# Layer 1 self-attention: probabilities normalised on GpSimd before the product, values held stationary on TensorE

### What does this kernel compute?

```python
def _L1_attn_ref(x, Wq, bq, Wk, bk, Wv, bv, Wo, bo, gamma, beta):
    q = jnp.einsum('bsd,dhk->bshk', x, Wq) + bq
    k = jnp.einsum('bsd,dhk->bshk', x, Wk) + bk
    v = jnp.einsum('bsd,dhk->bshk', x, Wv) + bv
    scores = jnp.einsum('bqhk,bshk->bhqs', q, k) * scale        # 1 / 8
    attn = jax.nn.softmax(scores, axis=-1)
    ctx = jnp.einsum('bhqs,bshk->bqhk', attn, v)
    y = x + jnp.einsum('bqhk,hkd->bqd', ctx, Wo) + bo
    ...                                                         # layer norm of y
x = x + _L1_attn_ref(_layernorm(x, axis=-1), ...)
```

### What was edited?

The exponentials are summed by VectorE, which takes the reciprocal; GpSimd multiplies the probabilities by it in place, before they are transposed. Their buffer goes from two to four. V loses its column of ones and becomes the stationary operand, the transposed probabilities the moving one, so that the product comes out as heads by tokens, two heads on the two halves of the partitions of one bank. The normalisation after the product and the transposes of the output are gone; ScalarE copies the product straight to the projection's operand. Scores run four steps ahead in place of three, and inverse_sum two.

```diff
-        V1 = BIG[:, 8192:12352].rearrange("p (n s h d) -> p n s h d", n=2, s=2, h=H)
-        PH1 = BIG[:, 12352:14400].rearrange("p (n t) -> p n t", n=2)
+        V1 = BIG[:, 8192:12288].rearrange("p (n s h d) -> p n s h d", n=2, s=2, h=H)
+        PH1 = [BIG[:, 12288:13312], BIG[:, 13312:14336]] + [QK[:, 4 + 2 * n:6 + 2 * n, :].rearrange("p a t -> p (a t)") for n in range(2)]
...
# GpSimd
-                    pool.memset(V1[:, :, :, :, 64:65], 1.0).then_inc(setup_pool, 1)
                     ln_root(p, 0)
-                    for it in range(GROUPS - 1):
-                        ln_root(p, it + 1)
-                        root(p, it, 0)
+                    for m in range(GROUPS * HALVES):
+                        it, e = m // HALVES, m % HALVES
+                        if e == 3 and it:
+                            root(p, it - 1, 0)
+                        if e == 1 and it:
+                            ln_root(p, it)
+                        pool.wait_ge(inverse_ready.sem, inverse_ready.at(p, 0, m))
+                        pool.tensor_tensor(tile(PH1[m % 4], 8), tile(PH1[m % 4], 8), last(RD[:, 8 * (m % 4):8 * (m % 4) + 8], P), ALU.mult
+                                           ).then_inc(scaled.sem, 1)
                     root(p, GROUPS - 1, 0)
...
# TensorE
-                        pe.wait_ge(exp_ready.sem, exp_ready.at(p, 0, m))
+                        pe.wait_ge(scaled.sem, scaled.at(p, 0, m))
...
-                def product(m, r):
+                def product(m):
...
                     for x in range(4):
-                        mm = pe.matmul(dst[:, x * 65:(x + 1) * 65], PT[:, m % 2, r, tok(x)], V1[:, pair % 2, s, 8 * h + 2 * x + r, :],
-                                       start=True, stop=True)
+                        for r in range(2):
+                            mm = pe.matmul(dst[64 * r:64 * r + 64, tok(x)], V1[:, pair % 2, s, 8 * h + 2 * x + r, :], PT[:, m % 2, r, tok(x)],
+                                           start=True, stop=True)
                     mm.then_inc(pv_done.sem, 1)
-                    freed[5] = on_ready, on_ready.at(p, 0, 2 * m + r)
-
-                def outputs(n, half, b):
-                    dst = bank(b)
-                    pe.wait_ge(on_ready.sem, on_ready.at(p, 0, 4 * n + 3))
-                    for c in range(4):
-                        mm = pe.transpose(dst[:, tok(c)], ON1[:, n % 2, tok(4 * half + c)], ident)
-                    mm.then_inc(ot_psum.sem, 1)
-                    freed[b] = ot_ready, ot_ready.at(p, 0, 2 * n + half)
+                    freed[5] = ot_ready, ot_ready.at(p, 0, m)
...
                 for m in range(total):
-                    if m + 3 < total:
-                        scores(m + 3)
-                    if m + 1 < total:
-                        transposes(m + 1, 0)
-                    product(m, 0)
+                    if m + 4 < total:
+                        scores(m + 4)
...
+                    if m + 1 < total:
+                        transposes(m + 1, 0)
+                    product(m)
                     if done:
-                        outputs(n, 0, 7)
-                    if m + 1 < total:
-                        transposes(m + 1, 1)
+                        project(n, 6)
...
-                    if done:
-                        outputs(n, 1, 6)
-                    product(m, 1)
+                    if m + 1 < total:
+                        transposes(m + 1, 1)
...
# ScalarE
+                def outputs(m):
+                    act.wait_ge(pv_done.sem, pv_done.at(p, 0, m))
+                    if m >= 2 and m % 2 == 0:
+                        act.wait_ge(y_psum.sem, y_psum.at(p, 0, m // 2 - 1))
+                    act.activation(OT1[:, 4 * (m % 2):4 * (m % 2) + 4, :], tile(PS[5]), ACT.Copy).then_inc(ot_ready.sem, 1)
...
# VectorE
-                def normalise(m, r):
...
+                def inverse_sum(m):
+                    rd = RD[:, 8 * (m % 4):8 * (m % 4) + 8]
+                    total_of = SS1[:, m % 2, :]
+                    dve.wait_ge(exp_ready.sem, exp_ready.at(p, 0, m))
+                    dve.tensor_reduce(total_of, tile(PH1[m % 4], 8), AX_X, ALU.add).then_inc(sum_taken.sem, 1)
+                    dve.wait_ge(sum_taken.sem, sum_taken.at(p, 0, m))
+                    dve.reciprocal(rd, total_of).then_inc(inverse_ready.sem, 1)
...
                 for m in range(total):
-                    if m + 3 < total:
-                        take_max(m + 3)
-                    normalise(m, 0)
+                    if m + 4 < total:
+                        take_max(m + 4)
+                        shift(m + 4)
...
-                    if m + 3 < total:
-                        shift(m + 3)
-                    normalise(m, 1)
+                    if m + 2 < total:
+                        inverse_sum(m + 2)
```

More of the change, by code:

```diff
@@ L162, in decoder @@
         HALF = sb("HALF", [P, GB])
+        SS1 = sb("SS1", [P, 2, 8])
         ONES = sb("ONES", [P, P])
@@ L198, in decoder @@
         Q1 = BIG[:, 4096:8192].rearrange("p (n c t) -> p n c t", n=2, c=8)
-        V1 = BIG[:, 8192:12352].rearrange("p (n s h d) -> p n s h d", n=2, s=2, h=H)
-        PH1 = BIG[:, 12352:14400].rearrange("p (n t) -> p n t", n=2)
+        V1 = BIG[:, 8192:12288].rearrange("p (n s h d) -> p n s h d", n=2, s=2, h=H)
+        PH1 = [BIG[:, 12288:13312], BIG[:, 13312:14336]] + [QK[:, 4 + 2 * n:6 + 2 * n, :].rearrange("p a t -> p (a t)") for n in range(2)]
         OT1 = BIG[:, 14400:15424].rearrange("p (c t) -> p c t", c=8)
         BVB = BIG[:, 14400:15424].rearrange("p (c t) -> p c t", c=8)
-        ON1 = QK[:, 4:8, :].rearrange("p (n a) t -> p n (a t)", n=2)
         KN = BIG[:, 0:1024].rearrange("p (n t) -> p n t", n=2)
@@ L343, in decoder @@
         t_psum = signal("t_psum", quarters)
+        sum_taken = signal("sum_taken", {"L1a": HALVES})
+        inverse_ready = signal("inverse_ready", {"L1a": HALVES})
+        scaled = signal("scaled", {"L1a": HALVES})
         s2_psum = signal("s2_psum", {"L2a": GB * 2})
         p_ready = signal("p_ready", {**quarters, "L2a": GB * 2})
[L346 to L349, removed]
+        pv_done = signal("pv_done", {**units, "L2a": GB})
+        on_ready = signal("on_ready", cross(GB))
+        ot_psum = signal("ot_psum", each(("L0a", "L1x", "L2x")))
+        ot_ready = signal("ot_ready", {**each(("L0a", "L1x", "L2x", "L2a")), "L1a": HALVES})
         y_psum = signal("y_psum", {**each([p for p in PHASES if p not in ("scan", "L3a", "L0x")]), "L1a": GB})
@@ L602, in _ @@
                 if p == "L1a":
-                    if p != run[0]:
-                        pool.wait_ge(x_updated.sem, x_updated.before["L1a"])
-                    pool.memset(V1[:, :, :, :, 64:65], 1.0).then_inc(setup_pool, 1)
                     ln_root(p, 0)
-                    for it in range(GROUPS - 1):
-                        ln_root(p, it + 1)
-                        root(p, it, 0)
+                    for m in range(GROUPS * HALVES):
[7 more added lines that the diff above has]
+                                           ).then_inc(scaled.sem, 1)
                     root(p, GROUPS - 1, 0)
@@ L1034, in transposes @@
                     for x in range(4):
-                        mm = pe.transpose(PS[4][:, tok(x)], PH1[:, m % 2, tok(4 * r + x)], ident)
+                        mm = pe.transpose(PS[4][:, tok(x)], PH1[m % 4][:, tok(4 * r + x)], ident)
                     mm.then_inc(t_psum.sem, 1)
-                def product(m, r):
+                def product(m):
                     pair, s, h = m // 4, m % 4 // 2, m % 2
-                    if h == 0 and r == 0:
+                    if h == 0:
                         pe.wait_ge(v_ready.sem, v_ready.at(p, 0, 4 * pair + 2 * s + 1))
-                    pe.wait_ge(p_ready.sem, p_ready.at(p, 0, 2 * m + r))
+                    pe.wait_ge(p_ready.sem, p_ready.at(p, 0, 2 * m + 1))
                     dst = bank(5)
                     for x in range(4):
-                        mm = pe.matmul(dst[:, x * 65:(x + 1) * 65], PT[:, m % 2, r, tok(x)], V1[:, pair % 2, s, 8 * h + 2 * x + r, :],
-                                       start=True, stop=True)
+                        for r in range(2):
+                            mm = pe.matmul(dst[64 * r:64 * r + 64, tok(x)], V1[:, pair % 2, s, 8 * h + 2 * x + r, :], PT[:, m % 2, r, tok(x)],
+                                           start=True, stop=True)
                     mm.then_inc(pv_done.sem, 1)
-                    freed[5] = on_ready, on_ready.at(p, 0, 2 * m + r)
-                def outputs(n, half, b):
-                    dst = bank(b)
-                    pe.wait_ge(on_ready.sem, on_ready.at(p, 0, 4 * n + 3))
-                    for c in range(4):
-                        mm = pe.transpose(dst[:, tok(c)], ON1[:, n % 2, tok(4 * half + c)], ident)
-                    mm.then_inc(ot_psum.sem, 1)
-                    freed[b] = ot_ready, ot_ready.at(p, 0, 2 * n + half)
```

(50 more changed lines are left out.)

### Where does the old version spend its time?

How to read it: one execution, slowest core, us unless ns; L and a number is a source line. 1 busy time by engine, 2 the same in 40 slices (tenths; PEclk the granted TensorE clock), 3 DMA queues, 4 the chain that set the end, 5 groups by cost and what they waited for, 6 DMA issues and landing times.

```text
span 1751.0 us, 24843 instructions
## 1 busy us (share of the span) xinstructions
PE 1248.0 (71%) x8870; PEld 822.9 (47%) x8882; DVE 1150.0 (66%) x2830; ACT 780.1 (45%) x1466; POOL 165.1 (9%) x139
## 2 busy tenths in 40 slices
PE   4998889964599999989953488988888940000485
PEld 2655555532468888845532354555554420000353
DVE  2655457877656676568857666777675449998354
ACT  1544346654354454436646432666342413433242
POOL 2210101300000000011101000120000000000121
PEclk7888798986799999979976777899899975555698
DMA  3000300000000000000000000000000330000100
GB/s 118 13 13 11 143 7 7 8 1 0 1 1 1 1 1 1 7 7 13 7 1 0 1 1 7 7 7 1 1 0 1 78 78 0 0 0 14 50 16 19
DMA packets 28857, 28.16 MB, mean 16 GB/s; under 512 B 12240, under 2 KB 23504, under 8 KB 27856
## 3 DMA queue, kind: packets, MB, share of 16 engines
q1 hardware_dynamic: 28752, 26.76, 5.2%
HBM read 20.20 MB, written 6.55 MB: 15 GB/s over the span
## 4 chain that ended last, share of the span: by engine, by line
PE 50%; DVE 22%; issue 13%; ACT 9%; DVEq 2%; POOL 2%; DMA 1%; SPq 1%; POOLq 0%; ACTq 0%
PE PSA L892 3%; PE PSA L1045 3%; PE PSA L882 3%; PE PSA L1330 2%; PE PSA L732 2%; DVE BIG L2637 2%; PE PSA L738 2%; PE PSA L715 2%; PE PSA L1062 2%; PE PSA L1025 2%; PE PSA L999 2%; ACT BIG L1602 2%; PE PSA L1011 2%; PE PSA L1006 2%; DVE BIG L2629 2%
## 5 line engine op out<-in xcount | busy, mean ns | idle before, releaser
L1609 ACT ACTIVATE QK<-PSA 128x512 f32<-128x512 f32 x192 | 104.7, 595 | 110.3 <-PE PSA L892 110.1
L1360 PE MATMUL PSA<-ROWS,ONES 1*128 1x512 f32 x8 | 5.4, 760 | 204.5 <-DVE BIG L2676 204.5
L2083 DVE TENSOR_TENSOR BIG<-PSA,MX 128x1024 f32<-128x1024 f32 x96 | 117.5, 1224 | 12.2 <-PE PSA L892 9.3
L882 PE MATMUL PSA<-BIG 32*128 32x512 f32 x384 | 114.3, 685 | 15.0 <-DVE BIG L2083 13.9
L2079 DVE TENSOR_REDUCE MX<-PSA 128x8 f32<-128x1024 f32 x96 | 116.8, 1217 | 6.3 <-PE PSA L882 5.7
L556 POOL TENSOR_TENSOR RSTD<-VEPS,HALF 128x4 f32<-128x4 f32 x41 | 41.7, 1016 | 817.9 <-DVE VEPS L1964 817.9
L1602 ACT ACTIVATE BIG<-BIG 128x1024 f32<-128x1024 f32 x96 | 101.7, 1059 | 25.2 <-DVE BIG L2083 25.2
L892 PE MATMUL PSA<-K,BIG 128*128 128x128 f32 x768 | 107.0, 285 | 6.4 <-ACT BIG L1602 4.8
L892 PEld LDWEIGHTS PSA<-K,BIG 128*128 128x128 f32 x768 | 90.8, 146 | 40.1 <-ACT BIG L1602 28.1
L562 POOL TENSOR_SCALAR BIG<-BIG,COLS 128x512 f32<-128x512 f32 x52 | 80.5, 1565 | 261.0 <-ACT BIG L1594 140.5
L1360 PEld LDWEIGHTS PSA<-ROWS,ONES 1*128 1x128 f32 x8 | 1.4, 214 | 207.1 <-issue 207.0
(11 more groups left out here) (390 smaller groups left out, 3053.7 us busy)
## 6 DMA issues: line engine op xcount, KB each, us to landing
CTX<-in_ctx_t SPq DMA_DIRECT2D x16, 256.0 KB, 3.2
W<-in_w SPq DMA_DIRECT2D x1, 2048.0 KB, 7.2
W<-in_w SPq DMA_DIRECT2D x1, 1412.0 KB, 11.7
ROWS<-in_rows SPq DMA_DIRECT2D x1, 1232.0 KB, 8.8
scratch_q<-TMP SPq DMA_DIRECT2D x4, 256.0 KB, 2.0
W<-scratch_q SPq DMA_DIRECT2D x64, 16.0 KB
W<-in_w SPq DMA_DIRECT2D x2, 512.0 KB, 10.6
scratch_q<-BIG SPq DMA_DIRECT2D x4, 256.0 KB, 2.3
```

Source lines behind the costliest of these rows:

```text
L882: mm = pe.matmul(banks[n], QN[r, it % 2, tok(i)], KM[r, it % 2, i].rearrange("p r t -> p (r t)"), start=p != "L1x", stop=True, skip_group_ ...
L1609: act.activation(PT[:, m % 2, c, :], PS[4 + c], ACT.Copy).then_inc(p_ready.sem, 1)
L2083: dve.tensor_tensor(tile(PH[:, m % 2, :], 8), s, last(high, P), ALU.subtract).then_inc(shifted.sem, 1)
```

### What were the times without the change?

| | before |
|---|---|
| time, median of 3 runs | 1754.56 us (1752.78 to 1755.44) |
| profiled execution | 1752.75 us, its span 1751.0 us |
| TensorE / VectorE / ScalarE / GpSimd busy over the span | 71% / 66% / 45% / 9% |
| first to last product matmul of the stage (L1045) | 505.0 to 745.5 us |
| stretch 505 to 745 us: TensorE waited for VectorE's normalised output (L2193) | 8.0 us |
| same stretch: normalising, L2193 x63 / reciprocal, L2189 x63 | 26.8 us / 11.4 us |

### Faster or slower?

Run time went down by 1.4%.

The changed kernel takes 1730.09 us, the median of four runs (1726.17 to 1730.95), against 1754.52 us: a ratio of 0.9858, 95% interval 0.984 to 0.9875, so 24.4 us less. The execution profiled took 1730.95 us, its span 1729.2 us.

The account below looks back on a forecast made before the run. The prediction took TensorE to bound the stage: 15 us (transposes) + 19 (product) + 3 (end) - 7 (stalls) - 4 (start) = 26 us less, giving 1728 us, range 1711 to 1746.

Parts of the forecast that it names:

- Bound by TensorE: Stage the change touches: TensorE busy 58.02 of 60 us, VectorE only 38.55; chain of waits almost wholly through TensorE bursts.
- The transposes, 15 us: TensorE's output transposes go: bursts of 0.44 and 0.47 us every second step, 0.45 us a step, about 15 us in all.
- The product, 1.1 us against 1.68 us: Product with V on TensorE: alternating half-column matmuls take 1.1 us, not 1.68; 0.6 us a step, 19 us in all.
- VectorE nearly neutral: VectorE's work: two normalisations of 0.6 us go, one reduction of 1.22 us and a small reciprocal come.
- GpSimd's multiply, 2.7 us: GpSimd's multiply of 1024 elements: twice the 1.345 us of its 512, 2.7 us, within a step of 6.5 us.
- Stalls 7 us, start 4 us, end 3 us back: Attention stage: 7 us lost to stalls, mostly where VectorE updates the residual, 4 us to the longer start; end returns 3.
- The sum: Whole kernel: 15 + 19 + 3 - 7 - 4 = 26 us less, 1728 us.
- the 8.0 us wait that vanished: TensorE's PSUM wait on the normalisation of the output: said to go as well, with no size given.
- The way it could have gone slower: Steps: GpSimd's multiply and VectorE's passes slow each other, multiply some 6 us, step about 7.9 us, 1768 us; slower 0.07.

### Why was the prediction right?

**The cause.** The kernel is 24.4 us faster because TensorE, which filled 58 of 60 us in the middle of the attention stage before and 57 after, has less to do in each of 32 steps: its product with V takes 1.02 us and not two bursts of 0.84 us, and the output's transposes (0.44 and 0.47 us in every second step) are gone. Between the first and the last product its busy time fell from 231.5 to 198.4 us. When those two savings alone were undone in the changed kernel (the two halves of the columns filled one after the other, and four idle transposes a step), it took 1753.5 us, 1.0001 of the kernel before (0.9987 to 1.0015), with the new schedule and GpSimd's multiply still in place.

**Bound by TensorE.** This was right. With the halves of the product in turn alone, the stage became 11.1 us longer of 15.7 us added; with the idle transposes alone, 9.6 us of 14 us; with both, 23.2 us of 29.8. Between two thirds and four fifths of each added TensorE microsecond reaches the end. Part of the rest comes out of waits: with both savings undone TensorE idled 12.7 us between the first and the last product and not 16.1. What takes the remainder is not shown.

**The transposes, 15 us.** Right: 0.91 us for every second step, about 14 us inside the steps.

**The product, 1.1 us against 1.68 us.** The step was to price matmuls that alternate between two halves of the columns by the scores, which alternate between halves of the rows (1.09 us for eight). It measured 1.02 us: 21 us saved over 32 steps and not 19. The alternation carries 0.49 us of each burst: the same matmuls, half by half, took 1.51 us. That is still 0.17 us under the old 1.68 us, where the prediction held that eight in series, at 0.22 us each, would gain nothing; they take 0.19 us each. The Trainium skill, TensorEngine Tiling (Array Packing), Key Properties, says that different tiles can load weights and multiply in parallel; the two bursts agree.

**A cost left out.** The burst that follows the product is longer: 1.98 us and not 1.78 for the projection, 1.05 us and not 0.86 for a burst of values, and 1.98 us also when the halves were taken in turn. The kernel before had a part of it, behind its product (0.91 us for values) and behind its scores. An estimate of what is new comes from two undisturbed steps with the same bursts in them: they went from 15.67 to 13.73 us, 1.94 us less, where the product and the transposes alone give 2 x 0.66 + 0.91 = 2.23 us. So some 0.15 us a step, about 5 us over 32 steps, which the sum did not have. The rows show its size and place, and no run isolated it. The same section of the Trainium skill says that changing the tiling mode drains TensorE, which would do this; no run here shows the drain itself.

**VectorE nearly neutral.** Right: 154.3 us of work between the first and the last product before, 157.1 us after.

**GpSimd's multiply, 2.7 us.** Twice the 1.345 us of an addition of 512 elements was too much; it measured 1.90 us. Its place in the sum was right: cut to 8 columns, with 54 us less of GpSimd's work, the kernel took 1722.5 us and its stage was only 8.0 us shorter. It hides behind TensorE except at the start and in a few of the last steps.

**Stalls 7 us, start 4 us, end 3 us back.** The 7 us rested on a loop through scores, maximum, shift, sum, multiply and transposes of "about 9 us over two steps, nearly filled"; but 9 us in two steps of 6.5 us is not nearly filled, and no row gave the 7. In the steps TensorE waited 7.6 us for the multiply and 3.6 us for VectorE to empty the projection's bank, 11 us and not 7, and 4 us more for ScalarE than before. The place was partly right: the 3.6 us and 2.1 us of the 7.6 follow updates of the residual in the chain. The start cost 6.4 us: ahead of the first transposes there are now, one after another in the chain, a maximum (1.24 us) and a shift (1.23) of a later step, the sum (1.14), its reciprocal (0.21) and the multiply (1.91). The end gave 4.5 us.

**The sum.** In the steps TensorE's busy time fell by 33.1 us and its idle time rose by 6.9 us, 26.2 us in all (26.3 us from start to start of the products). With the start and the end, 26.3 - 6.4 + 4.5 = 24.4 us. The prediction had 34 us and 7 us for the same two, and both are close in part by luck. It named the 8.0 us wait that vanished and gave it no price; that wait makes up for half of the 15.7 us that TensorE waits now. And the product saved 2 us more than predicted, while the longer bursts behind it were left out.

**The way it could have gone slower** was that the multiply and VectorE slow each other until the loop through both bounds the step. The multiply stayed at 1.90 us in all 32 steps. VectorE's passes of 1024 elements kept their 1.21 to 1.23 us, but the schedule hardly put them to the test: only 6 of the 96 overlap a multiply, and none of the sums does. Only short tensor_scalars of VectorE were held, five of them to some 1.92 us in place of 0.34; one of the five lies on the chain, where it cost 1.6 us.

### What carries over to other kernels?

Where one engine fills a stage, price a change first by what it takes off that engine's chain, then check that the loop through the others still fits into the shorter step: here a multiply of 1.9 us on GpSimd in every step cost 8 us in all. Matmuls with a stationary of 64 columns are worth ordering so that neighbours fill different halves of the array (1.02 us against 1.51 us for the same eight), and the burst behind them should be charged up to 0.2 us. To find what a large change really gained from, put the saved work back as idle work and leave the rest in, all of it at once: each saving undone alone moved the median by 7 us, where runs of one kernel spread over 5 to 10 us, and settled little; both undone moved it by 23 us, back to the kernel before.

### What did the hardware show that was not expected?

GpSimd's multiply can hold a short VectorE operation for its whole length. The timeline of the changed kernel (start, length, engine, what ran):

```profile
563.58 0.20 DVE L2177 RECIPROCAL RD<-SS 128x8 f32<-128x8 f32 x1
563.70 2.41 DVE L1963 TENSOR_SCALAR XN<-X,MV,RSTD 128x128 f32<-128x128 f32 x3
563.87 1.90 POOL L614 TENSOR_TENSOR BIG<-BIG,RD 128x1024 f32<-128x1024 f32 x1 [3.53 <-DVE RD L2177]
```

Three tensor_scalars, SBUF to SBUF, of 0.34 us each take 2.41 us, because the second of them started at 563.93 us, 0.06 us behind the multiply, and lasted 1.92 us, until the multiply was done. The same happened five times in the stage, each time 0.05 to 0.07 us behind the multiply's start. With the multiply cut to 0.20 us the longest was 0.347 us. Over the middle of the stage the mean of this line went from 341 ns before to 725 ns. Not every operation is held. The maximum, which reads PSUM, kept its 1.22 us in the four steps in which it ran beside a multiply, one of them here:

```profile
587.83 1.90 POOL L614 TENSOR_TENSOR BIG<-BIG,RD 128x1024 f32<-128x1024 f32 x1 [7.96 <-DVE RD L2177]
588.41 0.28 DVE L2187 TENSOR_TENSOR TMP<-PSA,PQ 128x128 f32<-128x128 f32 x1
588.61 1.22 DVE L2163 TENSOR_REDUCE MX<-PSA 128x8 f32<-128x1024 f32 x1
```

Batch-norm statistics of 128x128 from SBUF (L1939) ran beside a multiply twelve times and took 281 ns, as in the kernel before. The sum of 1024 elements, which reads SBUF, never ran beside one, so its 1209 ns say nothing. The Trainium skill, GPSIMD Engine Reference, Specifications, says that GpSimd's SBUF interfaces are shared with VectorE, with contention for its instructions in a 2-port mode or with two SBUF inputs; the 1.92 us against 0.347 us agree for tensor_scalar, though no view names its mode. No run here shows the case of two SBUF inputs.
